# A macaron layer on one core: the state product moved behind the transposition, spread to blocks; the output projection in high and low parts

## The diff under test

- The roles in `scores` are swapped: the keys are masked by parity of head (KM), the queries are copied as they are (QT).
- `state` computes only the blocks of each head pair (8 products of 36 columns instead of 2 of 144), so U is a fourth as wide; `state_sum` and `state_scale` work on that width, and a new GpSimd step `state_wide` spreads it to blocks of zeros and values (UW).
- The state's product leaves `values` (16 small products in 28 of the 32 tiles) and is added in `back`, on the turned result, as 2 products of QT with UW.
- The output projection is done in three single passes on split operands: WO is split once (`wo_split`), the turned Y in each tile, by ScalarE (high) and VectorE (`wo_low`).
- The fetched rows, their hidden values and TE lie in slot 0, so an expert stage starts once the unit that read slot 0 is through, and no longer after every pending down product. Six units of the feed are held back to its end, two of the units after each expert stage run over its last slots, and the turned rows of groups 6, 5 and 4 are loaded in halves during the second expert stage instead of before it. Four experts' low weights are stored away instead of three.
- All places on the time axis are set anew.

```diff
@@ -77,6 +78,8 @@
     c[:, C_TOK:C_TOK + NT + PADS] = 2 * (np.arange(NT + PADS)[None, :] * P + p[:, None])
     c[:, C_OWN:C_OWN + GT] = (p[:, None] // 32) == np.arange(GT)[None, :]
     c[:, C_ROW:C_ROW + E] = np.arange(E) * ES - 1
+    for ao in range(2 * 2):
+        c[:, C_PAIR + ao * 4:C_PAIR + ao * 4 + 4] = ((p[:, None] // 32) == np.arange(4)[None, :]) * ((p[:, None] // DH) % 2 == ao % 2)
     c[:, C_SEG:C_SEG + E * GT] = np.arange(E * GT)[None, :] % GT != 0
     for q in range(P):
         if q % 32 < HEADS:
...
-            xt_copy=-4.17, xt_low=-4.02, beta=-2.79, beta_tanh=-2.8, beta_decay=-2.56, decay=-2.38, decay_read=-1.88)
-WHEN2 = dict(stats=5.87, power=5.96, scale=6.3, xt=6.69, xt_copy=6.88, xt_low=6.91, gap=0.1, rout=7.34, rout_copy=7.27, rturn=7.72, top=7.93,
-             top_tanh=7.84, rank=8.79, place=8.93, scatter=9.9, every=1.0)
-FEED = dict(split=-1.52, split_every=0.29, stats=-3.17, power=-3.02, scale=-2.42, half=0.18, xt=-1.98, xt_copy=-2.03, xt_low=-2.03, gap=0.08,
-            rout=-1.56, rout_copy=-1.51, rturn=-1.39, top=-1.39, top_tanh=-1.15, rank=-0.74, place=-0.64, scatter=-0.57, every=0.14, unit=-1.35,
-            unit_every=0.21, table=1.04, ends=-2.04, slots=-1.5, blank=0.45, fixed=3.48, low_dve=-0.49)
+WHEN = dict(scores=-0.12, mask=0.36, select=0.73, turn_copy=-0.31, back=0.87, attend=1.33, proj=-1.97, rope=-1.53, v_copy=-1.51, rope_sum=-1.11,
+            turn=-0.46, values=0.58, ocopy=0.79, wo_turn=1.48, wo_copy=1.6, wo_low=1.58, state=0.1, phi_exp=-0.96, state_sum=0.68, state_scale=1.03,
+            state_wide=2.0, wo=1.86, phi=-0.84, wo_add=2.43, tile_stats=-8.57, tile_stats2=2.5, sum=-12.11, bias=-0.69, stats=-5.41, power=-4.88,
+            scale=-4.62, xt=-4.36, xt_copy=-4.19, xt_low=-3.9, beta=-2.99, beta_tanh=-2.51, beta_decay=-2.54, decay=-2.32, decay_read=-2.42)
+WHEN2 = dict(stats=5.93, power=6.03, scale=6.41, xt=6.82, xt_copy=6.96, xt_low=7.03, gap=0.01, rout=7.41, rout_copy=7.55, rturn=7.53, top=7.69,
+             top_tanh=8.06, rank=8.82, place=8.76, scatter=9.8, every=1.11)
+FEED = dict(split=-1.62, split_every=0.28, stats=-2.91, power=-2.74, scale=-2.4, half=0.03, xt=-2.05, xt_copy=-2.09, xt_low=-2.06, gap=0.13,
+            rout=-1.57, rout_copy=-1.55, rturn=-1.36, top=-1.41, top_tanh=-0.81, rank=-0.71, place=-0.78, scatter=-0.62, every=0.21, unit=-1.37,
+            unit_every=0.22, table=3.74, ends=-3.71, slots=-1.85, blank=-1.74, fixed=3.74, low_share=0.51, held=0.21, held_every=0.22)
 RAMP = (6, 7)
-UNITS = dict(fill=-11.47, fill_every=0.59, after=33.15, after_every=0.36)
+UNITS = dict(fill=-11.23, fill_every=0.65, after=32.8, after_every=0.28)
 AFTER_UNITS = 14
+OVER = 2
+HOLD = 1
+HELD = 6
+RELOAD = (6, 5, 4)
 LAG = 3
 
-SLOT_OF = ((0, 1, 2, 0, 4, 3, 1, 2), (0, 2, 1, 3, 4, 2, 0, 5))
+SLOT_OF = ((0, 1, 2, 0, 4, 3, 1, 2), (0, 2, 1, 3, 4, 2, 1, 5))
 ROUTE_SLOT = 5
+SLOT_OF_ZERO = (3, 0)
 MB = 2
-AWAY = 3
+AWAY = 4
 A_SLOT = (0, 2)
 EARLY, LATE = (0, 1, 7, 2), (3, 4, 5, 6)
...
@@ -231,17 +240,23 @@
 
 
 
-    def experts(self, f):
+    def experts(self, f, over):
         self.phase = "experts"
-        self.units_by[f] = self.units
+        self.turn["experts", "G"] = 0
         for j in range(4):
             self.add("fetch", f, j)
+        if self.pending:
+            self.add("hidden", self.pending[-1][4], self.pending[-1][3])
+        while len(self.pending) > HOLD:
+            self.down()
         self.xg(f, 0)
         self.xg(f, 1)
         for j in range(SLOTS + 3):
             if j < SLOTS:
                 self.take(("g", f, j), "G")
                 self.add("expert_up", f, j)
+            while self.pending and j < SLOTS:
+                self.down()
...
@@ -252,6 +267,13 @@
                 self.xg(f, j + 2)
             if j + 4 < SLOTS:
                 self.add("fetch", f, j + 4)
+            for k, g in enumerate(RELOAD):
+                for h in range(2):
+                    if f == 1 and j == (2 * k + h + 2) * SLOTS // 9:
+                        self.add("xt_load", g, h)
+            if j >= SLOTS and over:
+                over.pop(0)()
+        self.phase = "feed"
 
     def xg(self, f, j):
         self.take(("xg", f, j))
@@ -261,17 +283,16 @@
 
     def stage(self):
         self.first()
-        self.experts(0)
-        self.phase = "feed"
-        self.attention([s for g in RAMP for s in self.shared(0, g)])
-        self.experts(1)
-        self.phase = "feed"
-        rest = [s for g in LATE for s in self.shared(1, g)]
+        ramp = [s for g in RAMP for s in self.shared(0, g)]
+        self.experts(0, ramp[:OVER])
+        self.attention(ramp[OVER:])
+        late = [s for g in LATE for s in self.shared(1, g)]
+        self.low_on = "dve"
+        self.experts(1, late[:OVER])
         self.sums(1, LATE + EARLY)
         for g in EARLY:
             self.add("store", g)
-        self.low_on = "dve"
-        for s in rest:
+        for s in late[OVER:]:
             s()
...
@@ -316,7 +337,7 @@
             for c in range(GT):
                 on(g + w["scatter"] + c * w["every"], lambda r=r, c=c: self.add("scatter", r[0], c))
         units = [s for g in range(NG) if g not in RAMP for s in self.shared(0, g)]
-        for k, unit in enumerate(units):
+        for k, unit in enumerate(units[:len(units) - HELD]):
             on(w["unit"] + k * w["unit_every"], unit)
         last = NG - 1 + w["table"]
         on(w["blank"], lambda: self.add("blank"))
@@ -325,11 +346,13 @@
         on(last, lambda: (self.take(("count", 0)), self.add("count", 0)))
         on(last + w["ends"], lambda: self.add("ends", 0))
         on(last + w["slots"], lambda: self.add("slots", 0))
+        for k, unit in enumerate(units[len(units) - HELD:]):
+            on(last + w["held"] + k * w["held_every"], unit)
         for at, _, step in sorted(items, key=lambda x: x[:2]):
-            self.low_on = "dve" if at > w["low_dve"] else "pool"
+            m = self.units
+            self.low_on = "dve" if int((m + 1) * w["low_share"]) > int(m * w["low_share"]) else "pool"
             step()
         self.low_on = "dve"
-        self.flush()
 
     def attention(self, fill):
...
@@ -359,7 +382,7 @@
             g, c = n // GT, n % GT
             put("tile_stats", n, 0, g, c)
             put("proj", n, n, before=lambda n=n: (self.take(("qk", n)), self.take(("v", n))))
-            for name in ("rope", "v_copy", "rope_sum", "phi_exp", "phi", "turn_copy", "mask", "select", "ocopy", "attend", "wo_copy", "wo_add"):
+            for name in ("rope", "v_copy", "rope_sum", "phi_exp", "phi", "turn_copy", "mask", "select", "ocopy", "attend", "wo_copy", "wo_low", "wo_add"):
                 put(name, n, n)
             put("turn", n, n, before=take(("turn", n)))
...
                 put("state_scale", n, n)
+                put("state_wide", n, n)
             on(n + WHEN["tile_stats2"], lambda g=g, c=c: self.add("tile_stats", 1, g, c))
+        on(-6.0, lambda: self.add("wo_split"))
         for g in range(NG):
             r, n = [], 4 * g
...
@@ -429,9 +454,6 @@
         self.add("slots", 1)
         for s in units[1:]:
             s()
-        self.flush()
-        for g in (6, 5, 4):
-            self.add("xt_load", g)
         self.add("lows_load")
 
     def score(self, n):
...
@@ -538,6 +562,8 @@
         part = zone(0, ZN)
         LOWS = EGU[1][:, E - AWAY:E, :, :].rearrange("p e k n -> p (e k n)")
         SLOT = [MEMR[:, k * SLOTW:(k + 1) * SLOTW] for k in range(5)] + [LOWS[:, 0:SLOTW]]
+        WOH = LOWS[:, SLOTW:SLOTW + KD * D].rearrange("p (k n) -> p k n", k=KD)
+        YTL = LOWS[:, SLOTW + KD * D:SLOTW + KD * D + KD * P].rearrange("p (k t) -> p k t", k=KD)
         XT = [[m[:, k * KD * GN:(k + 1) * KD * GN].rearrange("p (k n) -> p k n", k=KD) for k in range(2)] for m in SLOT]
         part = zone(ZN, ZH)
         XN = [part(GT * RW).rearrange("p (c d) -> p c d", c=GT) for _ in range(3)]
@@ -561,11 +587,12 @@
         MX = MXE.rearrange("p (e t) -> p t e", t=GT)
         RUN = part((NT + 1) * E).rearrange("p (t e) -> p t e", e=E)
 
-        part = zone(ZN, SIZE)
+        part = zone(0, SLOTW)
         XG = [part(RW) for _ in range(4)]
+        H = [part(2 * P) for _ in range(2)]
+        TE = [part(HE) for _ in range(2)]
+        part = zone(ZN, ZH)
         YS = [part(D) for _ in range(3)]
-        TE = [part(HE) for _ in range(2)]
-        H = [part(2 * P) for _ in range(2)]
         XGR, HTR = ([[part(D, F32R).rearrange("p (k t) -> p k t", k=2) for _ in range(2)] for _ in range(2)] for _ in range(2))
 
         part = zone(3 * SLOTW, ZN)
@@ -575,7 +602,7 @@
         VA = [f[:, 0:HEADS * VW].rearrange("p (h d) -> p h d", d=VW) for f in VF]
         XN.append(part(GT * RW).rearrange("p (c d) -> p c d", c=GT))
         part = zone(ZT, ZT + 1536)
-        KT = [part(2 * P).rearrange("p (a t) -> p a t", a=2) for _ in range(2)]
+        QT = [part(2 * P).rearrange("p (a t) -> p a t", a=2) for _ in range(2)]
         OT = part(4 * P)
...
@@ -583,14 +610,14 @@
```

(126 more changed lines are left out.)

## What the kernel has to compute

```python
x = x + 0.5 * ffn(layernorm(x), ...)
x = x + attn(layernorm(x), ...)
x = x + 0.5 * ffn(layernorm(x), ...)

def attn(x):            # 16 heads of 16, per head:
    q, k = rope(x @ Wq), rope(x @ Wk); v = x @ Wv
    beta = clip(sigmoid(x @ Wg + bg), 0.8, 0.9995)
    pq, pk = elu(q) + 1, elu(k) + 1
    for t in range(L):
        S = S * beta[t] + outer(pk[t], v[t]);  z = z * beta[t] + pk[t]
        y[t] = (pq[t] @ S) / (pq[t] @ z + 1e-6)
    return y @ Wo + bo

def ffn(x):             # 8 experts of width 176, the best 2 of each token; one shared of width 352
    combine = top2(softmax(x @ gate_w.T))        # normalised to sum 1
    out = sum_e combine[:, e] * ((silu(x @ w_gate[e]) * (x @ w_up[e])) @ w_down[e])
    return out + sigmoid(x @ shgate_w) * ((silu(x @ shw_gate) * (x @ shw_up)) @ shw_down)
```

## The kernel as it stood

| | |
|---|---|
| time, median of 3 | 981.95 us (979.88 to 986.6) |
| profiled execution | 988.18 us, span 986.4 us, mean granted TensorE clock 0.942 |
| busy, share of the span | TensorE 88%, VectorE 66%, ScalarE 53%, GpSimd 59% |

### Its profile

The page is one execution under the profiler, slowest core; times in us unless marked ns, Lnnn a source line. Parts: engine busy times, 40 slices in busy tenths (PEclk is TensorE's granted clock), DMA queues, the critical chain, the costliest instruction groups (busy, mean ns, idle before and its releaser), DMA issues. The chain is left out here.

```text
span 986.4 us, 26689 instructions
## 1 busy us (share of the span) xinstructions
PE 869.6 (88%) x8318; PEld 785.2 (80%) x8318; DVE 653.6 (66%) x2168; ACT 518.3 (53%) x1357; POOL 579.5 (59%) x661
## 2 busy tenths in 40 slices
PE   4787784699999978999999999996898899999996
PEld 4687684699999966777777777774798799999895
DVE  4687554477777456878778788674445677777343
ACT  5554331366666435666767567554322466666331
POOL 3888444366666516666778867765330366776541
PEclk9889987799999978999999999999898899999988
DMA  6737113354544524325435434054315354544599
GB/s 183 199 134 218 61 55 108 85 135 129 137 131 131 104 42 65 44 44 90 101 63 120 86 79 87 29 135 135 124 45 216 82 133 131 137 132 125 100 196 250
DMA packets 78533, 113.47 MB, mean 115 GB/s; under 512 B 9376, under 2 KB 67584, under 8 KB 76352
## 3 DMA queue, kind: packets, MB, share of 16 engines
q0 software_dynamic: 34208, 56.65, 25.0%
q1 hardware_dynamic: 44192, 55.12, 20.4%
HBM read 59.48 MB, written 52.26 MB: 113 GB/s over the span
## 5 line engine op out<-in xcount | busy, mean ns | idle before, releaser
L939 POOL DMA_INDIRECT expert_out<-MEM,YIDX x142 | 146.3, 1030 | 93.5 <-ACT MEM L1074 90.6
L905 POOL DMA_INDIRECT expert_rows<-MEM,POSU x128 | 129.3, 1010 | 90.1 <-DVE POSU L1239 57.2
L1492 PE MATMUL PSA<-EGUh,MEMR 128*128 x568 | 176.3, 352 | 2.2 <-issue 2.2
L1435 PE MATMUL PSA<-MEMR,SGUh 128*128 128x256 f32 x720 | 155.8, 300 | 2.8 <-issue 2.8
L1435 PEld LDWEIGHTS PSA<-MEMR,SGUh 128*128 128x128 f32 x720 | 122.0, 195 | 3.6 <-issue 3.5
L1450 PE MATMUL PSA<-SDh,MEMR 128*128 128x256 f32 (+1 forms) x384 | 93.6, 307 | 24.9 <-DVE MEMR L1215 18.5
L1042 ACT ACTIVATE MEM<-PSA 128x256 f32<-128x256 f32 (+1 forms) x96 | 36.6, 381 | 138.8 <-PE PSA L1435 74.0
L1492 PEld LDWEIGHTS PSA<-EGUh,MEMR 128*128 128x128 f32 x568 | 105.4, 192 | 4.1 <-issue 3.7
L1435 PE MATMUL PSA<-MEMR,SGUl 128*128 128x256 f32 x360 | 106.6, 296 | 2.2 <-issue 2.2
L1206 DVE TENSOR_TENSOR MEM<-PSA,MEM 128x256 f32<-128x256 f32 (+1 forms) x96 | 40.4, 421 | 97.8 <-ACT MEM L1042 90.7
L1450 PEld LDWEIGHTS PSA<-SDh,MEMR 128*128 128x128 f32 (+1 forms) x384 | 73.0, 210 | 28.1 <-DVE MEMR L1215 20.5
(11 more groups left out here) (177 smaller groups left out, 2471.0 us busy)
## 6 DMA issues: line engine op xcount, KB each, us to landing
MEM<-expert_rows SPq DMA_DIRECT2D x142, 130.0 KB
X<-expert_out POOLq DMA_DIRECT2D x32, 512.0 KB, 7.6
rows_turned<-EGUl SPq DMA_DIRECT2D x7, 1024.0 KB, 6.4
MEMR<-rows_turned SPq DMA_DIRECT2D x7, 1024.0 KB, 7.7
X<-in_L_attn_x SPq DMA_DIRECT2D x8, 512.0 KB, 5.5
X<-in_L_attn_bo POOLq DMA_DIRECT2D x8, 512.0 KB, 10.3
out<-X SPq DMA_DIRECT2D x8, 512.0 KB, 4.7
expert_rows<-FILL SPq DMA_DIRECT2D x30, 130.0 KB
```

The source lines that it names most:

```text
L905: pool.indirect_dma_start(out=rows_d[n.f], out_offset=bass.IndirectOffsetOnAxis(ap=POSU[:, k, i:i + 1], axis=0), in_=XN[n.xn][:, c, :], in ...
L939: pool.indirect_dma_start(out=y_d[f], out_offset=bass.IndirectOffsetOnAxis(ap=YIDX[:, j % 8:j % 8 + 1], axis=0), in_=YS[j % 3], in_offset= ...
L1435: last = mm(t[0:h, w * HALF:(w + 1) * HALF], SGU[b][:, w, k, j * P:j * P + h], XT[slot][a][:, k, hf * HALF:(hf + 1) * HALF], start=i == 0, ...
L1492: last = mm(t[:, 0:2 * HE], XGR[j % 2][a][:, k, :], EGU[b][:, bass.ds(e, 1), k, :], start=i == 0, stop=i == 3 * KD - 1)
```

## Timing with the edit

Faster: a run takes 1.4% less time than it did.

The changed kernel takes 969.75 us against 983.16 us of the kernel before (ratio 0.9856, 95% interval 0.9822 to 0.9891): 1.4% faster, where 3.6% were forecast, and above the range's upper end of 966 us.

A forecast was written before the change was run, and what follows sets the result against it. The prediction took TensorE to bound the attention stage, where most of the change acts. Attention 19 us, held units 9 us and the other transitions 7 us gave 982 - 19 - 9 - 7 = 947 us, 8 times in 10 between 930 and 966 us.

The forecast's parts named there:

- TensorE bounds the attention: Attention stage: TensorE, busy 48.76 of 50 us, sets the pace, so shortening its queue shortens the stage until VectorE comes close.
- kept 19 of 25 us: Attention tiles: of 25 us less TensorE work, 19 us shorten the kernel, as waits on VectorE and GpSimd grow.
- The state product for a wider one: Attention tiles: two 144-column products, 0.56 us, replace 32 small ones, 1.01 us; 0.45 us less in 28 tiles, 13 us.
- The output projection, 9 us: Attention tiles: six single passes, 0.72 us, replace four passes, about 1.0 us; 0.28 us less in 32 tiles, 9 us.
- The narrow state updates, 3 us: Attention tiles: the eight narrow state updates take 0.1 us less, 3 us in all.
- the three terms: TensorE savings in the attention: state product 13 us, output projection 9 us, narrow state updates 3 us; 25 us together.
- The transitions, 16 us: Around the expert stages: held units 9 us; spread reload, earlier fetches and two units over each expert tail 7 us.
- 9 were forecast for the feed: Before the first expert stage: six held units fill TensorE's idle hole and leave the feed; 9 us.
- The other side: Attention: VectorE and GpSimd pace tiles, in-order queues stall 0.7 us a tile, transitions' gain halved: 996 us; over 1% slower 0.04.

## Afterwards

### Why the prediction was wrong

The main cause: the change took 0.7 us of work a tile from TensorE, and the attention's tiles did not come faster (9.64 us each against 9.57), because VectorE's in-order queue took over the pace. It did so through a copy of 16 columns within on-chip memory, whose code the diff does not touch but which the new order of steps puts beside a GpSimd sum: its mean went from 0.80 to 1.50 us, 17.6 us more in 240 us. With that one copy moved to ScalarE the changed kernel takes 933.97 us, 0.9577 of the time before, where the change alone has 0.9856. The same move on the kernel before gains nothing (1.0041).

- **TensorE bounds the attention: right for before, and it stopped to be so.** It was busy 232.65 of 240 us before, 214.48 after. The prediction took VectorE to be near 7.5 us of a 9.1 us tile (the trace has 7.7 of 9.57) and kept 19 of 25 us; the attention's tiles kept none. It added VectorE's work from the new and removed instructions (0.2 us a tile) and held all other durations fixed. Busy time measured instead: 17 us more in 240 us, 0.7 us a tile at 9.6 us each. This is the step that failed: the duration of an untouched instruction was not a constant, and the new places on the time axis were given no price. In the kernel before, the copy already ran from 0.17 to 2.2 us, a sign that it waits inside its own busy time.
- **Why it got slower.** GpSimd's sum of 512 columns waits for the end of VectorE's rotation, and starts within 0.2 us of it in 19 of 25 tiles before and in 16 after. The copy came closer. Before, the norm's statistics stood in between, and it started 0.76 us or more behind the rotation's end, in every fourth tile, where operations on the decays came in as well, 3 us, when the sum was over. After, it starts 0.25 to 0.43 us behind it, and nearly the whole sum is still to come. The traces show the wait itself: before, 19 of 25 copies end 0.04 to 0.06 us after a GpSimd computation, and the six with none beside them take 0.17 us each; after, none is alone. That the copy's place decides is shown by a run: a few instructions earlier in the same queue its median is 0.18 us and the kernel takes 0.9734 of the time before. The Trainium skill, "SBUF — State Buffer", section "Who interferes with whom", says that a VectorE copy in a mode with two ports and a GpSimd instruction exclude each other for a whole instruction. The trace agrees as far as the durations go: in two samples after the change the copy, of 1.14 and 2.79 us, ended 0.04 and 0.06 us after GpSimd's sum. In which mode the copy ran, no run shows.
- **The state product for a wider one: right.** From its start to the next group's the replacement takes 0.58 us (481.19 to 481.77 us in the trace after), 0.56 forecast, in place of 1.01 us.
- **The output projection, 9 us: mis-sized.** The prediction compared four float32 passes by their busy span (1.03 us, with the end of the last one) with six single passes by their spacing (0.72 us, without it). From start to the next group's start it is 0.94 us in 16 of 24 tiles and 0.86 us in the others, against 0.79 us, and with the copy out of the way the busy time a tile differs by 0.07 us: 2 to 4 us in all. The low part's subtraction costs VectorE 0.41 us a tile: with the projection back in float32, and nothing else changed, the kernel takes 0.9717 of the time before. With the copy on ScalarE this part of the change is worth nothing either way (0.9577 with it, 0.9587 without).
- **The narrow state updates, 3 us: mis-sized the other way.** They were taken as 0.1 us less a tile, without a working. From start to the next group's start the update is about 0.55 us before and 0.25 us after, 0.3 us less or some 9 us in 28 tiles. One sample of each, with the next group:

```profile
484.21 0.65 PE L1580 MATMUL PSA<-MEM 128*128 128x144 f32 x4
484.80 1.08 PE L1410 MATMUL PSA<-EGUl,R 128*32 128x128 f32 x32
```

```profile
486.19 0.34 PE L1630 MATMUL PSA<-MEM 128*32 128x36 f32 x16 [0.95 <-issue]
486.46 0.44 PE L1664 MATMUL PSA<-CN,MEM 128*128 128x128 f32 x2
```

  So the sum of the three terms, 0.83 us a tile, came out right by luck, as two errors offset each other: with the copy on ScalarE TensorE's busy time is 0.86 us a tile below the kernel before. There the tiles do come 0.82 us faster (8.75 us against 9.57), which over 31 tiles is the 25 us that the prediction added up.
- **The transitions, 16 us: in the trace 21 us, by the runs less.** Around the attention's tiles the profiled span lost 21 us: 6.0 up to the first expert product, where 9 were forecast for the feed, and 14.9 (75.6 to 60.7 us) between the attention and the second expert stage. With the stages' change alone, the attention as before, the ratio is 0.9948, 5 us. Of the other 9 us, some 7 lie between the attention and the second expert stage, which takes 67.4 us there and 60.7 with the whole change; the rest is not located.
- **The other side.** The prediction's counter-case named VectorE and GpSimd as the new pace, by stalls of the in-order queues from the new order of issue, and that is what happened, though on an instruction that it did not name; its price of 0.7 us a tile over TensorE's old pace was ten times too high, since the pace only rose from 9.57 to 9.64 us.

### What to carry to other kernels

When an engine that is 97% busy is relieved, redo the sum for the next one with its durations under the new timing: an instruction whose shortest and longest run differ tenfold in the trace before (here 0.17 to 2.2 us for 16 columns) holds a wait, and a change elsewhere can double it. A new order of steps is such a change: ask what will run beside each operation in its new place. Look for copies within on-chip memory on VectorE beside GpSimd work, and give them to an engine that does not collide. Compare two groups of TensorE passes by start to next start, both of them, never one by busy span and the other by spacing.

### What the hardware showed unexpectedly

- A VectorE copy of 128 x 16 float32 within on-chip memory took 0.17 us at best and 2.8 us at worst; ScalarE does the same copy in 0.21 to 0.25 us, in all 96 copies of three kernels. Instructions of VectorE that read one operand from the accumulation banks kept their durations (the rotation's last two products, 0.41 us each, before and after).
- A waiting copy can lose to more than one GpSimd instruction. In the sample of 2.79 us it started before the sum did, beside a DMA issue of GpSimd, and ended only after the sum; in the kernel before, one that started 0.28 us ahead of the sum took 2.11 us and ended 0.05 us after it.
- It is not the copy alone. A VectorE operation on 128 x 4 with both operands in on-chip memory has a median of 0.17 us; in the feed it took 3.93 us once, beside a GpSimd subtraction, and ended 0.03 us after it:

```profile
39.92 3.93 DVE L1225 TENSOR_TENSOR GAP<-TOP 128x4 f32<-128x4 f32 x1
40.61 3.21 POOL L900 TENSOR_TENSOR EGUl<-MEM,EGUh 128x1408 fp32r<-128x1408 f32 x1
```
